# Keys and values projected once in four column tiles, and the weight preparation ahead of a gated layer reordered

### Which function is being tuned?

```python
def ternary_dequant(W):
    scale = jnp.mean(jnp.abs(W))
    Wq = scale * jnp.clip(jnp.round(W / scale), -1.0, 1.0)
    return W + jax.lax.stop_gradient(Wq - W)
def oct_ternary_linear(xp, W):                      # W: 8 components
    Wq = ternary_dequant(W)
    M = jnp.einsum('jik,jod->koid', S_OCT, Wq)      # S_OCT: signs of the octonion product
    return jnp.einsum('...id,koid->...ko', xp, M)
...
# x: 2 x 512 x 512 float32, 32 heads of 16, one key/value head, hidden width 1360
xn = _layernorm(x)
q = xn @ wq_w.T + wq_b; k = xn @ wk_w.T + wk_b; v = xn @ wv_w.T + wv_b   # k, v: 16 columns each
attn = softmax(causal(q @ k.T / 4)) @ v;  attn = attn @ wo_w.T + wo_b
h = silu(oct_ternary_linear(xn, w_gate)) * oct_ternary_linear(xn, w_up)
out = x + attn + oct_ternary_linear(h, w_down)
```

### Which lines change?

Keys and values are projected once each (32 columns) and the tokens are cut into four quarters of 256, whose results go to four column groups of TensorE, one for each 32 output partitions; one PSUM bank holds them all. The biased result goes to DRAM, and six transfers bring the keys back into the six bands. The values are turned in 2 transposes of 128x128 instead of 8 small ones. On VectorE the statistics, the thresholds and the ternary gate weight go ahead of the query remainders, and the ternary down weight is made ahead of the gated layer instead of inside it; one more gate expansion goes to ScalarE, and of the down weight's expansions each of the two engines does one chunk (8 pieces) ahead of the layer and one inside it (4 pieces at steps 2 and 3; before, 4 pieces at each of steps 2 to 5). `k_first`, `k_rest`, `k_cast` and `k_stack` come later.

```diff
-KV = BANDS + HD
+KV = 2 * HD
+KT = P // KV
+KN = TOK // KT
-BY_ACT = (2, 3)
+BY_ACT = ((3,), (2, 3), (2, 3))
+DOWN_FIRST = (0, 2)
-EXPANDED_AT = {2: (0, 0), 3: (0, 1), 4: (1, 0), 5: (1, 1)}
+EXPANDED_AT = {2: (1, 3, 0), 3: (1, 3, 1)}
...
 (sync)
+            sp.wait_ge(kf_ready, 1)
+            sp.dma_start(kv_dram, kvt[:]).then_inc(kv_st, 16)
+            sp.wait_ge(kv_st, 16)
+            sp.wait_ge(xt_ready, NT)
+            for r in range(len(PAIRS)):
+                sp.dma_start(kfull[r * HD:(r + 1) * HD, :].rearrange("e (j t) -> e j t", j=KT),
+                             kv_dram.rearrange("(j e) t -> e j t", j=KT)[0:HD]).then_inc(kfull_ld, 16)
             store_low(0)
...
 (scalar)
             down_sum()
+            act.wait_ge(tern_done, 1)
+            for c in BY_ACT[0]:
+                expand(c, 0, mg, range(J))
             q_first(3)
             x_high(1)
-            for u in range(4, B * DC):
-                q_first(u)
+            q_first(4)
             act.wait_ge(tern_done, 2)
-            for c in BY_ACT:
+            for c in BY_ACT[1]:
                 expand(c, 0, mu, range(J))
-            for b in range(B):
-                kv_full(b)
+                q_first(3 + c)
+            q_first(7)
+            kv_full()
+            act.wait_ge(tern_done, 3)
+            expand(DOWN_FIRST[1], 1, md, range(J))
...
             sigmoid(0, 0, P)
             q_second(0)
-            k_first()
             hidden_high(0, 0, P)
             sigmoid(0, 1, P)
             q_second(1)
-            k_cast()
             hidden_high(0, 1, P)
+            k_first()
...
 (vector)
             raw_sum(1)
-            dve.wait_ge(small_ld, 16 * 4)
-            q_rest(0)
             statistics(TILE_SETS[2])
             thresholds(slice(0, 2), 7, slice(0, 2))
+            negatives(0)
             normalise(TILE_SETS[2])
-            negatives(0)
             ternary(0)
+            q_rest(0)
             q_rest(1)
             expand(0, 0, mg)
             expand(1, 0, mg)
             q_rest(2)
             expand(2, 0, mg)
-            expand(3, 0, mg)
-            q_rest(3)
             negatives(1)
             ternary(1)
+            q_rest(3)
+            x_low(0)
             q_rest(4)
-            x_low(0)
+            expand(0, 0, mu)
+            expand(1, 0, mu)
             q_rest(5)
-            for c in range(DC):
-                if c not in BY_ACT:
-                    expand(c, 0, mu)
-            q_rest(6)
-            x_low(1)
             thresholds(slice(2, 3), 0, slice(0, 1))
             scales()
+            x_low(1)
+            q_rest(6)
+            negatives(2)
+            ternary(2)
             q_rest(7)
+            expand(DOWN_FIRST[0], 1, md)
             hidden(0, 0, P, first=True)
-            k_rest()
-            negatives(2)
             hidden(0, 1, P, first=True)
-            ternary(2)
...
                     if B * m + b == 2:
-                        for a in range(B):
-                            v_copy(a)
-                    if B * m + b == 3:
+                        v_copy()
+                        k_rest()
+                    if B * m + b == 5:
                         k_stack()
...
 (tensor)
             project_q(0)
-            project_q(1)
             nc.tensor.matmul(ps[:, 7, 0:2], ones[:], wsum[:, 0:2], start=True, stop=True).then_inc(total_ready, 1)
+            project_q(1)
...
-            def project_kv(b):
+            def project_kv():
                 for c in range(DC):
-                    last = nc.tensor.matmul(ps[0:KV, 6 + b, :], wkv_sb[:, c, :], xnT[:, c, b * T:(b + 1) * T],
-                                            start=c == 0, stop=c == DC - 1)
+                    for j in range(KT):
+                        last = nc.tensor.matmul(ps[j * KV:(j + 1) * KV, 6, 0:KN], wkv_sb[:, c, :], xnT[:, c, j * KN:(j + 1) * KN],
+                                                start=c == 0, stop=c == DC - 1)
-            def transpose_v(b):
-                for i in range(TT):
-                    at = b * TT + i
-                    last = nc.tensor.transpose(ps[:, 4, at * HD:(at + 1) * HD], kvf[BANDS:KV, at * P:(at + 1) * P],
-                                               identf[BANDS:KV, BANDS:KV])
+            def transpose_v():
+                for i in range(KN // P):
+                    last = nc.tensor.transpose(ps[:, 4, i * P:(i + 1) * P], kvt[:, i * P:(i + 1) * P], identf[:])
```

More of the change, by code:

```diff
@@ L54 @@
 MAXIMA_EARLY = {18: 0}
-BY_ACT = (2, 3)
-BUILT = [0, DC, 2 * DC - len(BY_ACT), 3 * DC - 2 * len(BY_ACT)]
-EXPANDED_AT = {2: (0, 0), 3: (0, 1), 4: (1, 0), 5: (1, 1)}
+BY_ACT = ((3,), (2, 3), (2, 3))
+BUILT = [sum(DC - len(by) for by in BY_ACT[:w]) for w in range(4)]
+BUILT_ACT = [sum(len(by) for by in BY_ACT[:w]) for w in range(4)]
+DOWN_FIRST = (0, 2)
+EXPANDED_AT = {2: (1, 3, 0), 3: (1, 3, 1)}
 DOWN_EVEN = [{4: (0, 1), 5: (1, 2), 6: (2, 3), 8: (3, 4), 9: (4, 5)},
@@ L111, in build @@
         bq_sb = sb("bq_sb", [P, DC])
-        bkv_sb = sb("bkv_sb", [KV, 1])
+        bkv_sb = sb("bkv_sb", [P, 1])
         bo_sb = sb("bo_sb", [P, D])
@@ L131, in build @@
         qhigh = ends[1].bitcast(BF16)[:, 4 * T:12 * T].rearrange("p (u t) -> p u t", u=B * DC)
-        kvf = early[0:KV, 2 * D:2 * D + TOK]
+        kvt = sb("kvt", [P, KN])
+        kfull = early[0:BANDS, 2 * D:2 * D + TOK]
         kfirst = early[0:BANDS, TT * D:TT * D + TOK // 2].bitcast(BF16)
@@ L165, in build @@
         q_dram = nc.dram_tensor("q_parts", [3, D, TOK], BF16, kind="Internal").ap()
+        kv_dram = nc.dram_tensor("keys_values", [P, KN], FP32, kind="Internal").ap()
         m_dram = nc.dram_tensor("minus_maxima", [NG, 2 * GH * TT, P], BF16, kind="Internal").ap()
@@ L182, in build @@
             sem("k_ready"), sem("kf_ready"), sem("k1_ready"), sem("kr_ready"), sem("kc_ready"), sem("kstack_ready"))
-        v_ready, vsb_ready = sem("v_ready"), sem("vsb_ready")
+        v_ready, vsb_ready, kv_st, kfull_ld = sem("v_ready"), sem("vsb_ready"), sem("kv_st"), sem("kfull_ld")
         wsum_ready, wsum_act, total_ready, schain, scales_ready = (sem("wsum_ready"), sem("wsum_act"), sem("total_ready"),
@@ L386, in q_second, with kv_full @@
                 nc.scalar.activation(qlow[:, u % QSLOTS, 0, :], qrest[u], ACT.Copy).then_inc(q2_ready, 1)
[L388 to L391, removed]
+            def kv_full():
+                act.wait_ge(k_ready, 1)
+                nc.scalar.activation(kvt[:], ps[:, 6, 0:KN], ACT.Identity, bias=bkv_sb[:, 0:1]).then_inc(kf_ready, 1)
             def k_first():
-                act.wait_ge(kf_ready, B)
-                nc.scalar.activation(kfirst, kvf[0:BANDS], ACT.Copy).then_inc(k1_ready, 1)
+                act.wait_ge(kfull_ld, 16 * len(PAIRS))
+                act.wait_ge(q_ready, B * DC)
+                nc.scalar.activation(kfirst, kfull, ACT.Copy).then_inc(k1_ready, 1)
             def k_cast():
@@ L425, in expand_down @@
                 if n in EXPANDED_AT:
-                    c, part = EXPANDED_AT[n]
-                    act.wait_ge(tern_done, 3)
-                    expand(BY_ACT[c], 1, md, range(part * J // 2, (part + 1) * J // 2))
+                    _, c, part = EXPANDED_AT[n]
+                    expand(c, 1, md, range(part * J // 2, (part + 1) * J // 2))
             for n in range(TT):
@@ L489, in _ @@
                         q_second(B * m + b)
+                    if B * m + b == 4:
+                        k_cast()
                     expand_down(B * m + b)
@@ L549, in k_rest @@
                 dve.wait_ge(k1_ready, 1)
-                nc.vector.scalar_tensor_tensor(out=krest, in0=kfirst, scalar=bands_sb[:, 0:1], in1=kvf[0:BANDS],
+                nc.vector.scalar_tensor_tensor(out=krest, in0=kfirst, scalar=bands_sb[:, 0:1], in1=kfull,
                                                op0=ALU.mult, op1=ALU.add).then_inc(kr_ready, 1)
@@ L556, in k_stack, with v_copy @@
                                                op0=ALU.mult, op1=ALU.add).then_inc(kstack_ready, 1)
[L558 to L561, removed]
+            def v_copy():
+                dve.wait_ge(v_ready, 1)
+                nc.vector.tensor_copy(v_sb[:].rearrange("p (j i) e -> p j i e", j=KT)[:, :, :, 0:HD],
+                                      ps[:, 4, 0:KN].rearrange("p (i j e) -> p j i e", j=KT, e=KV)[:, :, :, HD:KV]).then_inc(vsb_ready, 1)
             def negatives(w):
@@ L566, in negatives @@
                     dve.wait_ge(built, BUILT[w])
-                if w == 2:
-                    dve.wait_ge(built_act, len(BY_ACT))
+                    dve.wait_ge(built_act, BUILT_ACT[w])
                 nc.vector.tensor_scalar(neg[:], raw[:, w * F:(w + 1) * F], nthr[:, w:w + 1], None,
@@ L616, in _ @@
             dve.wait_ge(thr_ready, 2)
+            negatives(0)
             normalise(TILE_SETS[2])
-            negatives(0)
             ternary(0)
+            dve.wait_ge(small_ld, 16 * 4)
+            q_rest(0)
             q_rest(1)
@@ L720, in _ @@
```

(31 more changed lines are left out.)

### What did one profiled run look like?

How to read it: one execution, slowest core, us unless ns; L and a number is a source line. 1 busy time by engine, 2 the same in 40 slices (tenths; PEclk the granted TensorE clock), 3 DMA queues, 4 the chain that set the end, 5 groups by cost and what they waited for, 6 DMA issues and landing times.

```text
span 331.3 us, 5087 instructions
## 1 busy us (share of the span) xinstructions
PE 318.6 (96%) x1909; PEld 153.8 (46%) x1909; DVE 223.7 (68%) x376; ACT 162.7 (49%) x284; POOL 102.0 (31%) x137
## 2 busy tenths in 40 slices
PE   6899999998999999899999999999999999999995
PEld 2544444444554445444545445545554454444441
DVE  4679984996455765776787687768876886851224
ACT  1526278757533333654555446544645464453420
POOL 4110003848444444432223213312332232222220
PEclk9999999999999999999999999999999999999999
DMA  8961000263100000010111011001101110000003
GB/s 251 383 220 35 32 32 33 81 184 117 35 0 3 0 0 4 0 32 22 50 49 32 23 50 50 26 28 50 49 15 39 49 36 17 34 3 33 35 33 127
DMA packets 16825, 18.94 MB, mean 57 GB/s; under 512 B 3969, under 2 KB 13185, under 8 KB 16801
## 3 DMA queue, kind: packets, MB, share of 16 engines
q1 hardware_dynamic: 15984, 18.06, 17.1%
q10 hardware_dynamic: 816, 0.56, 0.5%
HBM read 13.23 MB, written 5.37 MB: 56 GB/s over the span
## 4 chain that ended last, share of the span: by engine, by line
PE 77%; DVE 11%; issue 4%; ACT 2%; DMA 2%; SPq 2%; POOL 1%; POOLq 0%; DVEq 0%; ACTq 0%
PE ps L851 16%; PE ps L942 10%; PE ps L882 9%; PE ps L931 9%; PE ps L909 9%; PE ps L785 8%; PE ps L959 7%; DVE negm L685 6%; PE ps L905 4%; PE ps L791 2%; SPq L243 2%; DVE xnT L715 1%; DMA x_sb<-x 1%; PE ps L776 1%; PE ps L868 1%
## 5 line engine op out<-in xcount | busy, mean ns | idle before, releaser
L685 DVE TENSOR_REDUCE negm<-ps 128x4 f32<-128x1024 f32 (+2 forms) x96 | 98.6, 1037 | 21.3 <-PE ps L909 21.3
L851 PE MATMUL ps<-xhl,mgu 128*128 128x512 f16 (+1 forms) x352 | 78.9, 379 | 0.0
L503 ACT ACTIVATE mgu<-ps 128x512 f32<-128x512 f32 x80 | 47.3, 597 | 43.5 <-PE ps L931 42.0
L503 ACT ACTIVATE early<-ps 128x512 f32<-128x512 f32 x80 | 47.2, 596 | 41.4 <-PE ps L931 39.9
L931 PE MATMUL ps<-raw,kstack 98*128 98x512 bf16 x160 | 59.7, 380 | 0.1
L909 PE MATMUL ps<-kstack,raw 96*128 96x256 bf16 (+3 forms) x256 | 56.2, 299 | 0.0
L882 PE MATMUL ps<-mdT,hbuf 128*128 128x512 f16 (+1 forms) x176 | 52.4, 378 | 0.0
L851 PEld LDWEIGHTS ps<-xhl,mgu 128*128 128x128 f16 (+1 forms) x352 | 34.5, 99 | 38.5 <-issue 0.6
L905 PE MATMUL ps<-maskq,identb 128*128 128x128 bf16 (+2 forms) x176 | 43.0, 244 | 3.8 <-DVE negm L685 3.6
L344 POOL TENSOR_SCALAR_AFFINE_SELECT mgu<-mgu 128x512 f32<-128x512 f32 x32 | 20.3, 635 | 65.8 <-ACT mgu L503 65.6
L344 POOL TENSOR_SCALAR_AFFINE_SELECT early<-early 128x512 f32<-128x512 f32 x32 | 20.3, 634 | 63.5 <-ACT early L503 63.3
(11 more groups left out here) (92 smaller groups left out, 306.2 us busy)
## 6 DMA issues: line engine op xcount, KB each, us to landing
raw<-q_parts SPq DMA_DIRECT2D x96, 64.0 KB, 2.3
q_parts<-hbuf SPq DMA_DIRECT2D x8, 256.0 KB, 2.3
out<-x_sb SPq DMA_DIRECT2D x8, 256.0 KB, 2.0
early<-wqT SPq DMA_DIRECT2D x1, 1024.0 KB, 7.8
x_sb<-x SPq DMA_DIRECT2D x2, 512.0 KB, 11.9
wo_sb<-woT SPq DMA_DIRECT2D x1, 1024.0 KB, 15.7
q_parts<-hbuf SPq DMA_DIRECT2D x8, 128.0 KB, 1.7
raw<-wg SPq DMA_DIRECT2D x1, 680.0 KB, 9.6
```

The source lines that it names most:

```text
L503: nc.scalar.activation(dst, ps[:, 4 + s % 2, :].rearrange("p (h q) -> p h q", h=GH), ACT.Exp, scale=float(HD) ** -0.5).then_inc(exp_ready, 1)
L685: nc.vector.tensor_reduce(negm[:, g % 2, heads[0]:heads[-1] + 1, t], src, axis=AX.X, op=ALU.max, negate=True).then_inc(rows_used, 1)
L851: last = nc.tensor.matmul(ps[0:rows, bank, :], w[:, c, m * P:m * P + rows], xh[:, c, t], start=c == 0 and h == 0, stop=c == DC - 1 and h == 1)
```

### What were the times without the change?

| what | value |
|---|---|
| median of three runs | 334.55 us (334.45 to 335.13) |
| the profiled execution's own time | 333.03 us |
| its span | 331.3 us |
| granted TensorE clock | 1.0 in the whole span |
| TensorE / VectorE / ScalarE busy | 96% / 68% / 49% |
| chain that ended last | PE 77%, DVE 11%, issue 4%, ACT 2%, DMA 2% |
| VectorE's last query remainder ahead of the gated layer | starts 47.43, 0.74 us |
| the gated layer on TensorE | first block starts 50.35, steps 2 to 6 run from 57.94 without a gap, 3.5 us each |
| the key remainder on VectorE (`k_rest`) | 1.43 us |

### What happened to the run time?

The edit saved 1.2% of the run time.

The changed kernel takes 330.28 us (median, 329.33 to 331.09) against 334.5 us (333.1 to 335.13) of the kernel before beside it: ratio 0.9879, 95% interval [0.9832, 0.9925]. In 21 of 31 executions of the kernel before and 2 of 4 of the changed one (told by their mean granted clock and time, and seen in the traces of four of the experiments) the granted TensorE clock falls from 2.4 to 1.2 GHz for about 3.4 us near 140 us, behind a wait of TensorE of 1.5 us where the attention begins, and these end about 1.6 us later: before 334.6 against 333.1 us, changed 331.1 against 329.4. Like held against like, the change is worth 3.5 to 3.7 us where the medians differ by 4.2. The two profiled executions are without the fall, and no row ahead of 136 us is touched by it.

What follows compares the result with a forecast made beforehand. The prediction took TensorE to be saturated up to the gated layer and to bound the rest; 3.9 - 1.6 + 1.0 = 3.3 us won gave 331.2 us, between 329.6 and 333.4 us in 8 of 10 cases.

Steps and rivals of the forecast that it cites:

- The size of the projection: Key and value projection on TensorE ahead of the gated layer: about 1.9 us instead of 7.03, layer starting about 5.1 us earlier.
- What is given back ahead of step 2: Gated layer: ScalarE's down-weight chunk delays the first sigmoid, TensorE waits 1 us, so 3.9 us of about 5.1 stay won.
- The pile-up in step 2: Gated layer, step 2: VectorE's value copy, key remainder and four pieces stall TensorE by 1 to 2 us, charged as 1.6.
- The wait of 0.99 us at the first transposes of the down weight: TensorE's wait for the last down pieces at the first transposes falls away, counted as 1.0 us won.
- the sum of the prediction: Net gain through the gated layer to the first down transposes: 3.9 - 1.6 + 1.0 = 3.3 us.
- the whole gain: Rest of the kernel behind the gated layer, bound by TensorE, keeps the 3.3 us to the end.
- The path to "slower": Projection's column groups do not overlap, and sigmoid delay and step 2 pile-up cost some 2 us: about 336 us, chance 0.05.

### Why was the prediction right?

**The main cause.** Ahead of the gated layer TensorE hardly waits: in the trace of the kernel before it is busy for 34.52 of the 35 us from 15 to 50 us. The key and value projection costs it 1.93 us there instead of 7.03, because four column groups stream at the same time. Sent to one group, the same 16 matmuls took 7.09 us and the kernel was no faster than before (334.84 us against 334.37). With the new projection alone and the key passes (three of the operations that split the keys into bfloat16 parts) placed behind VectorE's down-weight expansions, the kernel took 330.62 us, ratio 0.9873 [0.9836, 0.9911], as much as the whole change (330.28 us, 0.9879 [0.9832, 0.9925]); with the reordering alone it took 333.21 us, 0.9974 [0.9951, 0.9997].

**The size of the projection was right.** The prediction took it from the weighted sums of the attention, which already used four groups: 2.37 us for 5120 columns, so 1.9 us for 4096. Measured 1.93, and the gated layer started at 45.26 us where 45.2 was said. The Trainium skill, "TensorEngine Tiling (Array Packing)", section "Theoretical Speedup", gives up to 4 times for a dimension of 32 or less; the trace agrees with 7.09 / 1.93 = 3.7.

**What is given back ahead of step 2 was over-estimated.** Step 2 is the first step of the gated layer whose products wait for hidden values, and these need a sigmoid on ScalarE. The prediction said that ScalarE, which now expands a chunk of the down weight first, would be free for it at 50.5 us, that TensorE would wait 1 us for the hidden values, and that step 2 would start at 54.0 instead of 57.94: 3.9 us won. The trace has 49.65, 0.60 and 53.15, so 4.79 us won, because VectorE had the ternary down weight ready at 46.9 instead of 47.8 us.

**The pile-up in step 2 is real, and smaller.** In that step VectorE has the value copy, the key remainder and four expansion pieces of the down weight ahead of the next hidden values. The prediction charged 1.6 us for it; TensorE waited 1.10. With the key passes moved to later steps the wait vanished and the last output projections started 1.17 us earlier. The wait of 0.99 us at the first transposes of the down weight fell away, as said. Up to there the sum of the prediction is 3.3 us; the trace has 76.54 - 71.71 = 4.83.

**The step that was missing is the end.** The prediction let the rest of the kernel keep the whole gain. It did so up to the last output projections (4.83 us earlier), but the last store then took 1.1 us longer to be reported done (SyncE waited 2.8 us for it instead of 1.7), so that the span is shorter by 3.7 us. A gain that was taken 1.5 us too small and a loss of 1.1 us that was not seen nearly cancel: that 331.2 us were predicted and 330.28 measured is in part luck. Without the longer store the median would have been about 329.2 us (an estimate, 330.28 - 1.1), below the low end of the predicted range, 329.6.

**The path to "slower" was not the one named.** The prediction named groups that do not overlap, with some 2 us of delays on top, about 336 us. With the overlap taken away the kernel took 334.84 us: the gain was gone, and the delays cost nothing that shows. The run that became slower, 336.67 us, had the new projection with overlapping groups, the old order ahead of the layer, and the key passes among VectorE's expansions inside it: there a key pass of 1.55 us and four expansion pieces of 3.66 us behind it held TensorE for 4.53 us at the first down transposes, and its granted clock fell to 1.2 GHz behind that wait. Moving the three key passes to later steps won back 6 us.

**What the order is worth** depends on what stands beside it. By itself it took the first down transposes 0.57 us forward. With the new projection and the late key passes it took them 2.1 us forward (from 72.60 with the old order to 70.52 with the new one); the last store took back 1.1 of that in the traced executions, and the medians are 330.62 and 329.7 us.

### What carries over to other kernels?

A narrow projection on a saturated TensorE is worth cutting along the tokens and spreading over the column groups: 3.7 of 4 was had here, and a stage of the same kernel that already does it gives the price beforehand. Where this shortens TensorE's stage, look for the next engine's list: three key passes of 1 to 1.7 us each, moved by a few steps, decided between 330.6 and 336.7 us. Before a reordering is credited with a gain, run it alone.

### What did the runs show of the hardware?

**VectorE's small expansions stretch while GpSimd works.** Four pieces of 128x170 float16 take 0.78 us or 2.62 us in the changed kernel. Its VectorE and its GpSimd there:
```profile
60.79 2.62 DVE L600 TENSOR_SCALAR md<-early,signs_sb 128x170 f16<-128x170 f16 x4
...
64.65 0.78 DVE L600 TENSOR_SCALAR md<-early,signs_sb 128x170 f16<-128x170 f16 x4
```
```profile
60.45 1.43 POOL L337 TENSOR_TENSOR hbuf<-hid,hbuf 128x512 f16<-128x512 f32 x1 [0.67 <-ACT hbuf L477]
61.85 1.15 POOL L325 TENSOR_TENSOR hbuf<-hbuf 128x512 bf16<-128x512 f32 x1
65.54 1.16 POOL L337 TENSOR_TENSOR hbuf<-hid,hbuf 128x512 f16<-128x512 f32 x1 [2.54 <-ACT hbuf L477]
```
The slow four lie on GpSimd's products from 60.45 to 63.0 us, the fast four in its gap from 63.0 to 65.54. In the kernel of 336.67 us four pieces took 3.66 us beside GpSimd's products from 73.61 to 77.39 us. A short overlap need not show: with the projection alone and late key passes, four pieces that began 0.19 us before a product ended took 0.78 us. The Trainium skill, "SBUF — State Buffer", section "SBUF: two separate sides", says that VectorE in a two-port mode and GpSimd lock each other out for whole instructions; the rows agree in the main, but none shows in which mode the expansions ran, and no run took GpSimd's work away to prove it.

**A packet of the instruction queue inside the last store.** In the three traces whose tail is 8.0 us (the change, the change with one column group, the change with later key passes) one packet of the instruction queue lands among the last packets of the last store; in the four with 6.9 us none does before the store has ended. The DMA queues of the changed kernel from 325.0 to 326.2 us (packets, MB, share of 16 engines):
```profile
q1 hardware_dynamic: 123, 0.22, 50.2%
q14 instruction: 1, 0.01, 1.6%
```
In all seven traces the longer tail and this packet go together; that it is the cause was not tried separately. The Trainium skill, "Runtime: NRT & Kernel Launch", section "Instruction fetch mechanics", calls the cost of fetching the next block of instructions mostly hidden; whether the packet here is such a fetch, and whether it costs the 1.1 us, no run shows.
